# Scales of the first normalisations on GpSimd, a cubic inverse root, the beta row in the product, and finer pieces at the end of the slots

**Profile.** The page is one execution under the profiler, slowest core; times in us unless marked ns, Lnnn a source line. Parts: engine busy times, 40 slices in busy tenths (PEclk is TensorE's granted clock), DMA queues, the critical chain, the costliest instruction groups (busy, mean ns, idle before and its releaser), DMA issues.

```text
span 523.3 us, 11305 instructions
## 1 busy us (share of the span) xinstructions
PE 408.7 (78%) x2984; PEld 377.1 (72%) x2984; DVE 295.0 (56%) x1073; ACT 234.6 (45%) x505; POOL 307.9 (59%) x358
## 2 busy tenths in 40 slices
PE   5898686759897699999847672159798879999990
PEld 3586375749797699999717562149787879999990
DVE  6956876756632223336899568867565222333562
ACT  3865656246453345555334322304663433555550
POOL 6400576725777777776561104775477777777751
PEclk9989889788998999999978675558799997999996
DMA  6900011312213323356075000131221233334825
GB/s 226 344 20 0 2 46 57 88 47 67 73 52 92 109 75 107 103 153 243 31 258 149 1 0 26 47 87 58 78 71 53 84 109 82 103 102 119 303 97 170
DMA packets 40938, 51.46 MB, mean 98 GB/s; under 512 B 7888, under 2 KB 28752, under 8 KB 40752
## 3 DMA queue, kind: packets, MB, share of 16 engines
q1 hardware_dynamic: 32240, 32.90, 21.7%
q0 software_dynamic: 8640, 17.84, 10.0%
HBM read 28.79 MB, written 21.92 MB: 97 GB/s over the span
## 4 chain that ended last, share of the span: by engine, by line
PE 42%; DVE 33%; issue 8%; POOL 6%; DMA 4%; SPq 3%; DVEq 2%; ACT 2%; POOLq 0%
PE psum L970 16%; PE psum L984 16%; DVE stats L1097 4%; POOL slot_x L595 3%; PE psum L957 2%; DVEq L1416 2%; POOL result L606 2%; DVE w_tile L1419 2%; DVE xn L1132 2%; PE psum L917 2%; DVE x_sb L1202 1%; DMA result<-qkv 1%; SPq L430 1%; SPq L431 1%; PE psum L873 1%
## 5 line engine op out<-in xcount | busy, mean ns | idle before, releaser
L595 POOL DMA_INDIRECT slot_x<-xn,slot x128 | 126.9, 992 | 90.6 <-issue 32.8
L970 PE MATMUL psum<-xg_t,w_tile 128*128 128x128 f32 x1136 | 162.1, 289 | 19.4 <-DVE xg_t L1418 16.2
L606 POOL DMA_INDIRECT result<-qkv x142 | 139.7, 984 | 54.1 <-issue 33.2
L970 PEld LDWEIGHTS psum<-xg_t,w_tile 128*128 128x128 f32 x1136 | 147.9, 203 | 24.5 <-DVE xg_t L1418 22.5
L984 PE MATMUL psum<-w_sb,h_t 128*128 x1136 | 158.8, 285 | 2.3 <-ACT h_t L746 2.1
L984 PEld LDWEIGHTS psum<-w_sb,h_t 128*128 128x128 f32 x1136 | 145.9, 201 | 3.2 <-issue 2.8
L746 ACT ACTIVATE h_t<-psum 128x512 f32<-128x512 f32 x142 | 84.8, 597 | 134.1 <-PE psum L970 133.2
L1418 DVE COPY xg_t<-psum 128x128 f32<-128x128 f32 x142 | 41.4, 291 | 161.5 <-PE psum L957 140.6
L752 ACT ACTIVATE qkv<-psum,qkv 128x128 f32<-128x128 f32 x142 | 52.3, 368 | 50.9 <-PE psum L984 50.9
L1419 DVE COPY w_tile<-w_sb 128x512 f32 x142 | 63.3, 446 | 0.6 <-issue 0.6
L957 PE MATMUL psum<-ident,qkv 128*128 128x128 f32 x142 | 40.9, 288 | 18.2 <-DMA qkv<-slot_x 14.9
(11 more groups left out here) (223 smaller groups left out, 429.2 us busy)
## 6 DMA issues: line engine op xcount, KB each, us to landing
qkv<-slot_x SPq DMA_DIRECT2D x142, 65.0 KB, 1.8
qkv<-result SPq DMA_DIRECT2D x16, 512.0 KB, 4.7
w_sb<-in_L_ffn_W SPq DMA_DIRECT2D x2, 2048.0 KB, 11.5
result<-qkv POOLq DMA_INDIRECT x142, 2.3
slot_x<-xn,slot POOLq DMA_INDIRECT x128, 2.4
out<-x_sb SPq DMA_DIRECT2D x8, 256.0 KB
slot_x<-empty SPq DMA_DIRECT2D x16, 65.0 KB
x_sb<-in_x SPq DMA_DIRECT2D x1, 1024.0 KB, 8.5
```

The source lines that it names most:

```text
L595: nc.gpsimd.indirect_dma_start(slot_x[l], bass.IndirectOffsetOnAxis(ap=slot[:, k, t:t + 1], axis=0), xn[:, t, :], None).then_inc(dispatche ...
L606: nc.gpsimd.indirect_dma_start(result[l], bass.IndirectOffsetOnAxis(ap=xg.bitcast(I32)[:, n % RING, AIM:AIM + 1], axis=0), y[:, n % RING, ...
L970: last = nc.tensor.matmul(bank[2 + o][:, t * P:(t + 1) * P], w1_tile[:, o, t * P:(t + 1) * P], xg_t[:, o, :], start=True, stop=True)
```

**Starting point.**

| | before |
|---|---|
| median of 3 runs | 523.84 us (523.03 to 524.38) |
| the profiled execution: its own time, its span | 525.07 us, 523.3 us |
| PE busy | 408.7 us (78%) |
| POOL busy | 307.9 us (59%) |
| DVE busy | 295.0 us (56%) |
| ACT busy | 234.6 us (45%) |
| granted TensorE clock, mean | 0.883 of full speed |

**Task.**

```python
x = x + conv0(ln(x, eps=1e-6))     # qkv, softmax over k, context, product with w_out, + b_out
t = x;  t = t + moe(ln(t, 1e-5), Wr, W1, W2, gelu)     # 8 experts, top 2, F = 512
f = ln(t, 1e-6) - mean over tokens                     # whitening, 4 groups of 32 channels
cov = (1 - 1e-7) * f @ f.T / (N - 1) + 1e-7 * I;  sig = cov / trace
P = I;  3 times: P = (3 P - P @ P @ P @ sig) / 2
x = t + (P / sqrt(trace)) @ f * gamma + beta
out = x + moe(ln(x, 1e-5), Wg, W1, W2, silu)           # 8 experts, top 2
```

**Patch.** It does these things:
- The inverse root of the variances is found with one cubic and one quadratic step in place of three quadratic ones and a shift.
- The scales (mean, inverse root, shift) of the first 16 tiles of layer 0 and the first 8 tiles of layer 1 are found on GpSimd. ScalarE normalises the rows that GpSimd normalised.
- beta is no longer added to x_sb on GpSimd; it is one row, with the constant logits beside it, that a matmul with one row of ones adds in the update's product. The pass over the logits that followed (second_logits) goes.
- The last level of chunks has four classes, and the last two result blocks are split: block 6 is loaded after slot 62 is given back, block 7 after the last.
- The summing of blocks 0 to 5 starts at slot 54, not 63, one or two pieces a slot; blocks 0 to 3 get their whitening scale there and are normalised on ScalarE from slot 64 on. The mean is taken from one block.
- GpSimd gives six slots back between the second and the third level of layer 0; in layer 1 two pieces of the last route run ahead of slot 0; the schedule of level 1 in layer 0 runs behind the attention.

```diff
-CLASSES = (1, 1, 2, 3)
+CLASSES = (1, 1, 2, 4)
+LATE_TILE = TILES - BLK
 FIRST_DONE = LEVEL_ENDS[2] + E
 SECOND_DONE = TOPK * LEVEL_TILES * 3 + E - 1
+THIRD_DONE = TOPK * LATE_TILE + E - 1
...
-COMBINE = ((0, 4), (4, 6), (6, 8))
-CENTRE_BLOCKS = 3
-RANK_AT = 2
-COMBINE_AT = 63
-LAST_ROUTE_ACT = 5
-LATE_NORM_AT = 5
+COMBINE = ((0, 4), (4, 6), (6, 7), (7, 8))
+CENTRE_BLOCKS = 1
+RANK_AT = (2, 0)
+COMBINE_AT = 54
+LAST_ROUTE_ACT = 4
+EARLY_NORM_AT = 64
+GIVE_BACK_FIRST = (6, 0)
...
-RSQRT_GUESS = float(0x5F3759DF)
+RSQRT_SHRINK = 3.0 / 8.0
+RSQRT_GUESS = float(0x5F3759DF) + 2.0 ** 23 * math.log2(RSQRT_SHRINK)
+CUBIC_FACTOR = RSQRT_SHRINK ** -2
...
-         ("route", 0): [Norm(0, 2, pool=BLK), Norm(2, GB, act=BLK), Norm(GB, BLOCKS, act=BLK)],
-         ("whiten",): [Norm(0, 6, dve=2, act=2), Norm(6, 8, dve=2, act=2)],
-         ("route", 1): [Norm(0, 2, act=BLK), Norm(2, 4, act=BLK), Norm(4, 8, act=BLK)]}
+         ("route", 0): [Norm(0, GB, "pool", act=BLK), Norm(GB, BLOCKS, act=BLK)],
+         ("whiten",): [Norm(0, 4, act=BLK), Norm(4, 7, dve=1, act=3), Norm(7, 8, dve=2, act=2)],
+         ("route", 1): [Norm(0, 2, "pool", act=BLK), Norm(2, 4, act=BLK), Norm(4, 8, act=BLK)]}
...
+            sp.dma_start(bias_row[:, 0:C], beta.rearrange("(o c) -> o c", o=1)).then_inc(affine_loaded, 16)
...
+                wait_returned(sp, l, THIRD_DONE - 1)
+                load_results(l, range(*COMBINE[2]))
                 if l + 1 == LAYERS:
                     for b in range(*COMBINE[0]):
                         store_out(b)
                 wait_returned(sp, l, SLOTS - 1)
-                load_results(l, range(*COMBINE[2]))
+                load_results(l, range(*COMBINE[3]))
...
-            def normalise_rows(norm):
-                pool.wait_ge(norm_scale_ready, norm.number)
-                for b in norm.blocks:
-                    for t in norm.tiles_of("pool", b):
-                        last = nc.gpsimd.tensor_scalar(xn[:, t, 0:C], x_sb[:, t, :], mean[:, t:t + 1], rstd[:, t:t + 1],
-                                                       ALU.subtract, ALU.mult)
-                    last.then_inc(norm_by_pool_done, 1)
+            scales = Count(scale_step)
+            def find_scale(tiles, count):
+                def then(instruction):
+                    scales.inc(instruction)
+                    scales.wait(pool)
+                mean_e, m2_e, mean_o, m2_o = (stats[:, tiles, c] for c in (1, 2, 4, 5))
+                n = tiles.stop - tiles.start
+                mdif, m2, msum, v_cubic, v_half = (t[:, 0:n] for t in pool_t)
+                mean_n, y, shift_n = (t[:, tiles] for t in (mean, rstd, shift))
+                pool.wait_ge(stats_ready, count)
...
+                then(nc.gpsimd.tensor_tensor(msum, mean_e, mean_o, ALU.add))
+                scales.inc(nc.gpsimd.tensor_scalar(m2, m2, 1.0 / C, LN_T_EPS, ALU.mult, ALU.add))
+                scales.inc(nc.gpsimd.tensor_scalar(mean_n, msum, 0.5, None, ALU.mult))
...
+                then(nc.gpsimd.tensor_scalar(y.bitcast(I32), m2.bitcast(I32), -0.5, RSQRT_GUESS, ALU.mult, ALU.add))
+                t = msum
+                then(nc.gpsimd.tensor_tensor(t, y, y, ALU.mult))
+                then(nc.gpsimd.tensor_tensor(t, t, v_cubic, ALU.mult))
+                then(nc.gpsimd.tensor_scalar(mdif, t, -10.0 / 3.0, None, ALU.add))
+                then(nc.gpsimd.tensor_tensor(t, t, mdif, ALU.mult))
+                then(nc.gpsimd.tensor_scalar(t, t, 5.0, None, ALU.add))
+                then(nc.gpsimd.tensor_tensor(y, t, y, ALU.mult))
+                then(nc.gpsimd.tensor_tensor(t, y, y, ALU.mult))
+                then(nc.gpsimd.tensor_tensor(t, t, v_half, ALU.mult))
+                then(nc.gpsimd.tensor_scalar(t, t, 1.5, None, ALU.add))
+                then(nc.gpsimd.tensor_tensor(y, t, y, ALU.mult))
+                then(nc.gpsimd.tensor_tensor(shift_n, mean_n, y, ALU.mult))
+                nc.gpsimd.tensor_scalar(shift_n, shift_n, -1.0, None, ALU.mult).then_inc(scale_by_pool_ready, 1)
...
-            normalise_rows(NORMS["route", 0][0])
+            find_scale(slice(0, GT), 1)
...
+                    find_scale(slice(0, LEVEL_TILES), 2)
                 dispatch(l, 0)
                 dispatch(l, 1)
+                for _ in range(GIVE_BACK_FIRST[l]):
+                    next(backs)
                 for j in (2, 3):
...
-                if l == 0:
-                    pool.wait_ge(affine_loaded, 48)
-                    for b in range(BLOCKS):
-                        wait_normed(pool, ("whiten",), b)
-                        add_bias(b, beta_sb)
...
+                    if l == 0 and s >= EARLY_NORM_AT:
+                        next(early_norm, None)
...
-            project_qkv(1, lambda b: gates(0, 0) if b == 2 else None)
+            project_qkv(1)
+            gates(0, 0)
+            norms = share_norm(NORMS["route", 0][0], range(GB))
+            for _ in range(GB):
+                next(norms)
             attend(1)
-            second_level = NORMS["route", 0][1]
-            norms = share_norm(second_level, second_level.blocks)
             turn_attn(1, norms)
             run(norms)
+            first, second, third = NORMS["whiten",]
+            early_norm = share_norm(first, first.blocks)
             slots(0, last_route(0))
-            early, late = NORMS["whiten",]
-            run(share_norm(early, early.blocks))
+            run(early_norm)
             for b in range(BLOCKS):
-                if b == LATE_NORM_AT:
-                    run(share_norm(late, late.blocks))
+                if b == 2:
+                    run(share_norm(second, second.blocks))
+                if b == 6:
...
+                    if l:
+                        nc.tensor.matmul(update_block(l, b)[:, j, 0:width], ones[0:1, :], bias_row[:], start=True, stop=False)
                     last = nc.tensor.matmul(update_block(l, b)[:, j, 0:width], tiles_t[j], weights,
-                                            start=True, stop=True)
+                                            start=not l, stop=True)
...
-                    if s == RANK_AT:
+                    if s == RANK_AT[l]:
...
-            def rsqrt(y, v, v_half, bits, t):
-                then(nc.vector.tensor_scalar(bits, v.bitcast(I32), 1, None, ALU.logical_shift_right))
-                then(nc.vector.tensor_scalar(y.bitcast(I32), bits, -1.0, RSQRT_GUESS, ALU.mult, ALU.add))
-                for n in range(3):
-                    then(nc.vector.tensor_tensor(t, y, y, ALU.mult))
-                    then(nc.vector.tensor_tensor(t, t, v_half, ALU.mult))
-                    last = nc.vector.scalar_tensor_tensor(y, t, 1.5, y, ALU.add, ALU.mult)
-                    if n < 2:
-                        then(last)
-                return last
-            def tile_stats(tiles):
+            def rsqrt(y, v, v_cubic, v_half, t, q):
+                then(nc.vector.tensor_scalar(y.bitcast(I32), v.bitcast(I32), -0.5, RSQRT_GUESS, ALU.mult, ALU.add))
+                then(nc.vector.tensor_tensor(t, y, y, ALU.mult))
+                then(nc.vector.tensor_tensor(t, t, v_cubic, ALU.mult))
+                then(nc.vector.scalar_tensor_tensor(q, t, -10.0 / 3.0, t, ALU.add, ALU.mult))
+                then(nc.vector.scalar_tensor_tensor(y, q, 5.0, y, ALU.add, ALU.mult))
+                then(nc.vector.tensor_tensor(t, y, y, ALU.mult))
+                then(nc.vector.tensor_tensor(t, t, v_half, ALU.mult))
+                return nc.vector.scalar_tensor_tensor(y, t, 1.5, y, ALU.add, ALU.mult)
...
+                    step.inc(nc.vector.tensor_tensor(rows, update[:, :, C:C + E],
+                                                     spread[:, tiles].unsqueeze(2).to_broadcast([P, BLK, E]), ALU.mult))
+                    step.inc(nc.vector.tensor_tensor(x_sb[:, tiles, :], x_sb[:, tiles, :], update[:, :, 0:C], ALU.add))
+                    step.wait(dve)
+                    nc.vector.tensor_tensor(rows, rows, update[:, :, C + E:C + 2 * E], ALU.add).then_inc(update_added, 1)
...
-                if j < 2:
-                    then(nc.vector.tensor_copy(edges[:, 1, :], floor_rows[:]))
-                elif j == 2:
-                    then(nc.vector.tensor_tensor(edges[:, 1, :], ceil_rows[:, 1, :], floor_rows[:], ALU.min))
-                    then(nc.vector.tensor_copy(edges[:, 2, :], floor_rows[:]))
-                else:
-                    then(nc.vector.tensor_tensor(edges[:, 1, :], ceil_rows[:, 1, :], edges[:, 0, :], ALU.max))
-                    then(nc.vector.tensor_tensor(edges[:, 2, :], ceil_rows[:, 2, :], edges[:, 0, :], ALU.max))
-                    then(nc.vector.tensor_copy(edges[:, 3, :], ceil_rows[:, 3, :]))
+                    round_rows(edges[:, classes, :] if last else ceil_rows[:, j, :], counted, True)
+                if j == 2:
+                    then(nc.vector.tensor_tensor(edges[:, 1, :], ceil_rows[:, 1, :], edges[:, 2, :], ALU.min))
+                elif last:
```

(153 more changed lines are left out.)

57 lines of the change are left out of this document (35 added, 22 removed).

**After the run.** New time over old: 1.0442, so slower.

| | before | after |
|---|---|---|
| median | 524.11 us (4 runs) | 547.12 us (4 runs, 546.19 to 548.23) |
| profiled execution, span | 523.3 us | 546.1 us |
| PE busy | 408.7 us | 439.1 us |
| DVE busy | 295.0 us | 279.8 us |
| POOL busy | 307.9 us | 298.4 us |

The ratio after to before is 1.0442, 95% interval 1.0414 to 1.047: slower, where 509.7 us had been forecast.

A forecast was written before the change was run, and what follows sets the result against it. Between the layers, where the change acts most, VectorE was taken to set the end. Terms -11 - 0.6 - 2.5 + 2.5 - 2 = -13.6, and about -0.5 for the slots, gave 509.7 us, range 500 to 518 us.

The forecast's parts named there:

- Whitening: Between the layers: less VectorE work behind the last slot ends the gram matrix 11 us earlier; the shorter inverse root gives 0.6.
- Ahead of the slots: Before the slots: the shorter inverse root, together with the schedule moved behind the attention, saves 2.5 us.
- Slots of layer 0: In layer 0's slots: six early give-backs and the new wait at slot 54 cancel within 1 us.
- Routing of layer 1: Layer 1's routing: doubled update matmuls and slower GpSimd steps, against the saved logits' pass and schedule copies, net 2.5 us more.
- Slots of layer 1: In layer 1's slots: GpSimd up to 10 us earlier, but TensorE waits at slot 54: no gain; about -0.5 for the slots.
- The end: After the last slot of layer 1: one block left to load and sum where two were, 2 us less.
- The strongest way to the other side: Slot 54 waits unabsorbed (9 us per layer), TensorE's clock falling (3 us each), layer 1's routing 4 us: about 526 us; slower 0.05.

**Why the prediction was wrong.**

The main cause of the measured outcome: 32 matmuls of one row, put between the 128-row products of the second layer's update, made the stretch from the update to the slots 24.9 us longer (42.2 to 67.1 us), and a new wait at slot 54, for results that were not there yet, made the second layer's slots 12.0 us longer. The gain that was forecast between the layers came in full. 524.1 us became 547.1; with the bias added by 128-row matmuls and the second layer's summing back at slot 63 the kernel took 513.9 us.

The points of the prediction, one by one:

- **Whitening, 11 us and 0.6 us less.** Right. Summing six blocks and normalising four during the slots took the stretch from the last slot to the update from 43.0 to 30.6 us, 12.3 less.
- **Ahead of the slots, 2.5 us less.** Nearly: 2.0 us. VectorE stood 3.5 us for GpSimd's scale, and its own had taken 3.6 us, so the move to GpSimd can have given little of it.
- **Slots of layer 0, within 1 us.** Outside: 1.9 us more. Slot 54's copy came 7.2 us earlier, counted from the first turn of the slots, which goes with the six early give-backs, and VectorE then stood 7.0 us for results. No run changes either alone, so how the two share the 1.9 us is not shown.
- **Routing of layer 1, 2.5 us more.** This is the step that failed, by 22 us. The prediction priced the bias as a doubling of a short row (2.26 us for a block), so at the old pace. For 128-row matmuls a small price holds: 32 of them cost the stretch 2.4 us. It did not ask what a one-row matmul does to its neighbours. Measured: each matmul starts 0.78 us after the last, where 128-row ones at the same clock start 0.48 us apart. The weight loads were bare: none began ahead of its own matmul, and none ran for the 0.28 us before it, where between 128-row matmuls the loads ran without idle time. The granted clock also stayed at 0.50 of full speed, 1.2 GHz, for all of the stretch, where before it had reached 0.91 within the first five blocks. Five blocks took 31 us in place of 7.5, and 11.4 us with the bias through 128 rows. As an estimate, 40 matmuls at 0.48 us would be 19.2 us, so of the 20 us between 31 and 11.4 some 12 us are bare loads and some 8 us the clock. The rank product stands behind these five blocks in TensorE's program, so it came late and VectorE stood 10.3 us for it. With the same bias through 128 rows the stretch was 43.5 us and the kernel 524.3 us; with one-row matmuls of zeros added to the kernel before it was 68.3 us and that kernel 549.1 us. So neither the number of matmuls, nor GpSimd's scale, nor the new order explains it. With the same 32 one-row matmuls ordered so that there are half as many changes between the forms, the stretch was 58.8 us and the kernel 539.7 us.
- **Slots of layer 1, 0.5 us less.** The second step that failed: 12.0 us more. The prediction saw the wait: slot 54 is reached before slot 48's results are back and loaded. It took the wait as absorbed, since GpSimd would be up to 10 us earlier once its wait of 10.5 us ahead of the third level was gone. That wait grew to 17.7 us: the third level started 27.4 us behind the first turn of the slots, 26.9 us before, as it waits for rows that ScalarE normalises among its slots. Slot 48 was given back 131.2 us behind the first turn, 131.5 us before. So the wait was not absorbed: VectorE stood 10.9 us, TensorE 9.2 us. With layer 1's sum back at slot 63 the kernel took 535.5 us.
- **The end, 2 us less.** Right: 1.7 us.
- **The strongest way to the other side** named slot 54 with 9 us in each layer and a falling clock, and 4 us for the routing, 526 us in all. Those terms do not add up to that: with the other savings kept they give about 536 us. It had the second loss, and not the first.

On the overlap, the Trainium skill (TensorE: Matmul & The Clock Gate, "The mechanism") says that a weight load overlaps matmuls in flight only where the row group differs, or goes to a background buffer. By the first half of that, 128-row loads behind 128-row matmuls would be the bare ones; the trace does not agree: those run without idle time (0.48 us from start to start), and the loads are bare where a one-row and a 128-row matmul, which share their first row, follow each other. The measurement decides.

On the clock, the Trainium skill (TensorE: Matmul & The Clock Gate, "What's actually happening") gives activity as what releases the lower clock. Here TensorE was shown as busy 30.85 of 31 us with the granted clock at 0.50, so the busy time that a profile shows for TensorE did not tell whether the clock would rise. What in these matmuls held it down, the bare loads, or the single row in half of them, no run here tells apart: with half as many bare loads it still stayed at 0.50.

**What to carry to other kernels.**

Price an added matmul by its form, not by its count: here a one-row matmul among full ones cost more than its own time, through bare weight loads and through the clock, and letting it use all rows was the cheap repair. Before work is moved up in an engine's order, read from the trace when its data lands; if the engine reaches that point earlier, everything behind it waits, and a gain hoped for upstream has to be shown at its own releaser. Look at what stands behind a lengthened stretch in TensorE's order, such as a small product that another engine waits for.

**What the runs showed of the hardware.**

- At the lower clock, a change between a one-row and a 128-row matmul left 0.28 us without a weight load ahead of the next one, both ways; within one form there was none. From start to start 128-row matmuls took 0.48 us, and with a change at each matmul 0.78 us.
- The granted clock stayed at 0.50 of full speed, 1.2 GHz, while one-row and 128-row matmuls alternated and TensorE was shown as busy almost without a break: for 31 us in the changed kernel, and for 30.8 us in the kernel before with one-row matmuls of zeros. With 128-row ones in their place it was 0.53 from 289.8 to 293 us and 1.00, which is 2.4 GHz, from 293 to 300 us.
- The scale on GpSimd, 23 instructions on 128 x 16 values in a chain of 17 dependent steps, took 7.2 us (49.92 to 57.15), where VectorE had needed 3.6 us for its own 20:

```profile
49.92 0.24 POOL L594 TENSOR_TENSOR pool_t<-stats 128x16 f32<-128x16 f32 x1 [10.46 <-DVE stats L1150]
...
56.89 0.26 POOL L617 TENSOR_SCALAR shift<-shift 128x16 f32<-128x16 f32 x1
```
